# First expert mixture: every product in 64x64 tiles, expert weights in one full-precision part

### Which function is being tuned?

```python
E, H = 8, 256                                   # experts, hidden width; D = 64
logits = xt @ Wr + br
probs = jax.nn.softmax(logits, axis=-1)
top_p, top_idx = jax.lax.top_k(probs, 2)
weights = top_p / top_p.sum(axis=-1, keepdims=True)
xn = (xt - mu) * jax.lax.rsqrt(var + LN_EPS)
xe = xn[None] * ln_g[:, None] + ln_b[:, None]
h = gelu(einsum('end,edh->enh', xe, W1) + b1[:, None])
y = einsum('enh,ehd->end', h, W2) + b2[:, None]
out = sum over the two chosen experts of weight * y
```

### Which lines change?

All products of the first mixture address the array in tiles of 64 rows and 64 columns, four of which cover it.

- `hidden`: each product of 128 output rows becomes two of 64.
- `outputs`: the 128 contracted rows are split in two halves. A step's four sums run in two phases (`part` 0 and 1); in phase 0 the first sequence takes the upper rows and the second the lower, in phase 1 crosswise. `m_part` orders the phases. For the last two steps, which have no first layer beside them, `last_outputs` keeps 128x64 tiles.
- `weights`: the transposed token weights stand in rows 0 to 7 (first sequence) and 64 to 71 (second) of a new fp32 tile `WG`, unrounded; the spreading is four fp32 products of 64x64 instead of two of 128x128 in the rounded format.
- `both_turned` transposes each sequence's weights to its own partitions (two small matmuls for one), ScalarE copies one half, VectorE the other.
- `SEL` halves in size, with one ScalarE copy less in an earlier phase; GpSimd clears `WG` as well.

```diff
-    for e in range(2 * E0):
+    for e in range(E0):
         for row in (e, 32 + e):
             c[row, C_SEL + e * D:C_SEL + (e + 1) * D] = 1.0
+        for row in (e, D + e):
+            c[row, C_SEL + (E0 + e) * D:C_SEL + (E0 + e + 1) * D] = 1.0
...
                     for o, half in enumerate(HALVES):
-                        last = nc.tensor.matmul(PS[:, HIDDEN + 2 * (j % 2) + o, 0:NP], MF[half, j * 128:(j + 1) * 128],
-                                                XM[half, p, :], start=True, stop=True)
+                        for c in range(2):
+                            w = j * 128 + c * D
+                            last = nc.tensor.matmul(PS[c * D:(c + 1) * D, HIDDEN + 2 * (j % 2) + o, 0:NP], MF[half, w:w + D],
+                                                    XM[half, p, :], start=True, stop=True)
                     last.then_inc(sem("m_h"), 1)
 
                 def weights(s, t):
                     p, q = divmod(t, PAIRS)
-                    need(pe, ("m_wb", t), ("r_low", BP))
+                    need(pe, ("m_wb", t), ("r_high", BP), ("r_low", BP))
+                    for o, half in enumerate(HALVES):
+                        for c in range(2):
+                            w = C_SEL + (E0 + 2 * q + c) * D
+                            last = nc.tensor.matmul(PS[c * D:(c + 1) * D, GATE + o, 0:NP], CO[half, w:w + D], WG[half, p, :],
+                                                    start=True, stop=True)
+                    last.then_inc(sem("m_w"), 1)
+
+                def outputs(t, part):
+
+                    p, q = divmod(t, PAIRS)
+                    if part == 0:
+                        need(pe, ("m_yw", t), ("m_g", 2 * E0 * p + 4 * q + 4))
+                    else:
+                        need(pe, ("m_part", t + 1))
+                    for k in range(2):
+                        for o in range(2):
+                            rows = HALVES[(o + part) % 2]
+                            for c in range(2):
+                                g = 4 * q + 2 * c + k
+                                last = nc.tensor.matmul(PS[c * D:(c + 1) * D, OUT + o, 0:NP],
+                                                        WI[rows, X_F2 + g * D:X_F2 + (g + 1) * D], GE[rows, ring(p, g), o, :],
+                                                        start=part == k == 0, stop=part == k == 1, skip_group_check=True)
+                    last.then_inc(sem("m_y" if part else "m_part"), 1)
...
+                def both_turned(p, bank):
                     for o in range(2):
-                        r = 4 * o + q
-                        last = nc.tensor.matmul(PS[:, GATE + o, 0:NP], SEL[:, r * 128:(r + 1) * 128], WT[:, p, :],
-                                                start=True, stop=True)
-                    last.then_inc(sem("m_w"), 1)
-
-                def outputs(t, o):
-                    p, q = divmod(t, PAIRS)
-                    if o == 0:
-                        need(pe, ("m_yw", t), ("m_g", 2 * E0 * p + 4 * q + 4))
-                    for k in range(2):
-                        for c in range(2):
-                            g = 4 * q + 2 * c + k
-                            last = nc.tensor.matmul(PS[c * D:(c + 1) * D, OUT + o, 0:NP],
-                                                    WI[:, X_F2 + g * D:X_F2 + (g + 1) * D], GE[:, ring(p, g), o, :],
-                                                    start=k == 0, stop=k == 1)
-                    if o == 1:
-                        last.then_inc(sem("m_y"), 1)
+                        for g in range(NT):
+                            c = ((p * NT + g) * 2 + o) * E0
+                            last = nc.tensor.matmul(PS[o * D:o * D + E0, bank, tiles(g)], WR[:, c:c + E0], ident[0:TT, 0:TT],
+                                                    start=True, stop=True, skip_group_check=True)
+                    return last
...
-                        outputs(t, 0)
+                        if s < STEPS:
+                            outputs(t, 0)
+                        else:
+                            last_outputs(t)
                     if s < STEPS:
                         for k in range(2, 4):
                             hidden(s // PAIRS, 4 * (s % PAIRS) + k)
-                    if s >= LAG:
-                        outputs(t, 1)
+                        if s >= LAG:
+                            outputs(t, 1)
...
-                            need(act, ("r_turned", p + 1), ("clear", 1))
-                            high_weights(p, E0, 4 + p).then_inc(sem("r_high"), 1)
+                            need(act, ("r_turned", p + 1), ("clear", 2))
+                            nc.scalar.copy(WG[0:E0, p, :], PS[0:E0, 4 + p, 0:NP]).then_inc(sem("r_high"), 1)
...
-                    need(dve, ("r_high", p + 1))
-                    low_weights(p, E0, 4 + p).then_inc(sem("r_low"), 1)
+                    need(dve, ("r_turned", p + 1), ("clear", 2), ("r_high", p + 1))
+                    v.tensor_copy(WG[D:D + E0, p, :], PS[D:D + E0, 4 + p, 0:NP]).then_inc(sem("r_low"), 1)
```

More of the change, by code:

```diff
@@ L146, in program @@
         WL = sb("WL", [128, Y_W], F32R)
-        SEL = sb("SEL", [128, E0 * 128], F32R)
+        SEL = sb("SEL", [128, E0 * D], F32R)
         RC = sb("RC", [NL, 1])
@@ L1172, in _ @@
                 FIRST = {1: query, 4: exps3, 7: lambda b: exps1(b, 0), 8: lambda b: exps1(b, 1), 9: turned3, 10: weighed}
-                PREPARED = {1: (8,), 3: (9,), 4: (0, 10), 7: (1,), 8: (2,), 9: (3, 4), 10: (5,), 11: (6, 7)}
+                PREPARED = {1: (8,), 4: (0, 10), 7: (1,), 8: (2,), 9: (3, 4), 10: (5,), 11: (6, 7)}
                 def prepared(e):
@@ L1185, in prepared @@
                     else:
-                        half = (e - E0) * E0 * D
-                        nc.scalar.copy(SEL[:, half:half + E0 * D], CO[:, C_SEL + half:C_SEL + half + E0 * D])
+                        nc.scalar.copy(SEL[:, :], CO[:, C_SEL:C_SEL + E0 * D])
                 def opened(b):
@@ L1596, in program @@
         WT = sb("WT", [128, BP, NP], F32R)
+        WG = sb("WG", [128, BP, NP])
         NK = 288
@@ new lines, in last_outputs @@
+                def last_outputs(t):
+                    p, q = divmod(t, PAIRS)
+                    need(pe, ("m_yw", t), ("m_g", 2 * E0 * p + 4 * q + 4))
+                    for k in range(2):
+                        for o in range(2):
+                            for c in range(2):
+                                g = 4 * q + 2 * c + k
+                                last = nc.tensor.matmul(PS[c * D:(c + 1) * D, OUT + o, 0:NP],
+                                                        WI[:, X_F2 + g * D:X_F2 + (g + 1) * D], GE[:, ring(p, g), o, :],
+                                                        start=k == 0, stop=k == 1, skip_group_check=True)
+                    last.then_inc(sem("m_y"), 1)
@@ L1687, in _ @@
                         for p in range(BP):
-                            turned(p, E0, 4 + p).then_inc(sem("r_turned"), 1)
+                            both_turned(p, 4 + p).then_inc(sem("r_turned"), 1)
                     if s < STEPS:
@@ L1838, in _ @@
             def _(pool):
+                nc.gpsimd.memset(WG[:, :, :], 0.0).then_inc(sem("clear"), 1)
                 nc.gpsimd.memset(WT[:, :, :].bitcast(F32), 0.0).then_inc(sem("clear"), 1)
-                pool.wait_ge(sem("clear"), 1)
+                pool.wait_ge(sem("clear"), 2)
                 for p in range(BP - 1):
@@ L1849, in _ @@
                         nc.gpsimd.memset(XK[:, :].bitcast(F32), 0.0).then_inc(sem("clear"), 1)
-                        pool.wait_ge(sem("clear"), 2)
+                        pool.wait_ge(sem("clear"), 3)
                         nc.gpsimd.memset(KA[D:128, :, :, :], 0.25).then_inc(sem("clear"), 1)
-                        pool.wait_ge(sem("clear"), 3)
+                        pool.wait_ge(sem("clear"), 4)
                     if p == 1:
```

### What does the profiler show before the change?

How to read it: one execution, slowest core, us unless ns; L and a number is a source line. 1 busy time by engine, 2 the same in 40 slices (tenths; PEclk the granted TensorE clock), 3 DMA queues, 4 the chain that set the end, 5 groups by cost and what they waited for, 6 DMA issues and landing times. The chain is left out here.

```text
span 699.5 us, 15186 instructions
## 1 busy us (share of the span) xinstructions
PE 657.6 (94%) x6053; PEld 505.3 (72%) x6053; DVE 407.5 (58%) x832; ACT 374.8 (54%) x1033; POOL 229.5 (33%) x204
## 2 busy tenths in 40 slices
PE   9988999999999999999989999689999999999895
PEld 5777788898989898989855555466666666657555
DVE  3557475857585857675742333347777777764331
ACT  4666684747465555565255555235555455546431
POOL 4074444445353535444300451033232222201001
PEclk9999999999999999999999999959999999998999
DMA  8200000000000000000000000000000000000000
GB/s 272 113 2 3 1 1 2 3 1 2 1 2 2 1 2 2 1 2 2 1 1 1 1 1 1 0 1 2 1 1 1 1 0 2 1 0 1 1 17 17
DMA packets 5214, 8.23 MB, mean 12 GB/s; under 512 B 3608, under 2 KB 4120, under 8 KB 4760
## 3 DMA queue, kind: packets, MB, share of 16 engines
q1 hardware_dynamic: 4552, 7.20, 3.2%
q10 hardware_dynamic: 592, 0.07, 0.1%
HBM read 6.71 MB, written 0.55 MB: 10 GB/s over the span
## 5 line engine op out<-in xcount | busy, mean ns | idle before, releaser
L1333 POOL TENSOR_TENSOR STD<-STD,NN 91x492 f32<-91x492 f32 (+1 forms) x96 | 104.2, 1100 | 147.2 <-DVE NN L1486 80.7
L1486 DVE SCALAR_TENSOR_TENSOR NN<-ST,PS 91x492 f32<-91x492 f32 x96 | 62.7, 659 | 54.5 <-PE PS L940 54.2
L940 PE MATMUL PS<-ST 128*91 128x123 f32 x768 | 92.6, 271 | 1.9 <-DVE ST L1495 1.8
L940 PE MATMUL PS<-NN 128*91 128x123 f32 (+1 forms) x768 | 89.8, 267 | 2.1 <-DVE NN L1486 2.1
L940 PEld LDWEIGHTS PS<-ST 128*91 128x91 f32 x768 | 83.5, 159 | 7.3 <-DVE ST L1495 2.7
L940 PEld LDWEIGHTS PS<-NN 128*91 128x91 f32 x768 | 81.1, 159 | 10.2 <-DVE NN L1486 6.6
L1980 PE MATMUL PS<-QR,KA 128*128 128x270 f32 x256 | 71.8, 411 | 0.0
L1495 DVE SCALAR_TENSOR_TENSOR ST<-PS,STD 91x492 f32<-91x492 f32 (+1 forms) x96 | 56.4, 599 | 26.4 <-POOL STD L1333 18.5
L2096 DVE TENSOR_SCALAR CL<-PS,K 128x270 f32<-128x270 f32 x144 | 65.7, 496 | 9.5 <-PE PS L1980 4.1
L1212 ACT ACTIVATE STD<-ST 91x492 f32<-91x492 f32 (+1 forms) x96 | 51.1, 571 | 33.5 <-DVE ST L1495 33.4
L2037 ACT ACTIVATE EX<-CL,NG 128x540 f32<-128x540 f32 x64 | 46.8, 743 | 32.7 <-DVE CL L2096 32.6
(11 more groups left out here) (347 smaller groups left out, 1211.4 us busy)
## 6 DMA issues: line engine op xcount, KB each, us to landing
TP<-taps SPq DMA_DIRECT2D x1, 1204.0 KB, 15.7
MA<-mat SPq DMA_DIRECT2D x1, 1120.0 KB, 7.4
MF<-mat SPq DMA_DIRECT2D x1, 1024.0 KB, 12.7
WI<-wide SPq DMA_DIRECT2D x1, 902.0 KB, 8.9
CO<-const SPq DMA_DIRECT2D x1, 512.0 KB, 15.1
MQ<-mat SPq DMA_DIRECT2D x1, 512.0 KB, 15.9
out<-OS SPq DMA_DIRECT2D x8, 45.0 KB
XA<-xpatch SPq DMA_DIRECT2D x1, 256.0 KB, 3.1
```

The source lines that it names most:

```text
L940: last = nc.tensor.matmul(PS[0:NL, PINV + q, h % 4 * SW + c0:(h % 4 + 1) * SW], x[:, h, 0:NL], x[:, h, c0:SW], start=True, stop=True)
L1333: nc.gpsimd.tensor_tensor(TD[:, 4 * q:4 * q + 4, c0:SW], SA[:, 4 * q:4 * q + 4, c0:SW], NN[0:NL, 4 * q:4 * q + 4, c0:SW], ALU.subtract).th ...
L1486: v.scalar_tensor_tensor(out=NN[0:NL, own, :], in0=ST[0:NL, b % 2, own, :], scalar=N_S, in1=heads4(PS[0:NL, PINV + q, 0:4 * SW]), op0=ALU. ...
```

### How fast was the old version?

| what | before |
|---|---|
| executions, us | 701.5, 703.7, 717.6 |
| median, us | 703.7 |
| span of the profiled execution, us | 699.5 |
| TensorE matmul busy, us (share of the span) | 657.6 (94%) |
| VectorE busy, us | 407.5 (58%) |
| ScalarE busy, us | 374.8 (54%) |
| the first mixture, from its first to its last second-layer product, us in the span | 357 to 443 |
| TensorE busy of 25 us, in 375 to 400 and in 400 to 425 | 25.0 and 25.0 |
| granted clock in both stretches | 1.00 |

### What happened to the run time?

Faster: a run takes 0.81% less time than it did.

| what | before | after |
|---|---|---|
| median of all 20 executions each, us | 704.74 | 702.44 |
| the faster executions of each, after / before (95% interval) | | 0.9919 (0.9899 to 0.9939) |
| span of the profiled execution, us | 699.5 | 697.0 |
| first mixture, first first-layer product to the start of the experts' last sum, us | 356.90 to 443.22 = 86.32 | 358.87 to 438.86 = 79.99 |

The kernel became 0.8% faster, about 5.7 us of 704. The two medians differ by less, because ten of the 20 executions after (nine of them at a mean granted clock of 0.926 to 0.964, where the others had 0.971 to 0.979) and five of the 20 before were slower ones, which the ratio leaves out; why there were more of them after is not known.

A forecast was written before the change was run, and what follows sets the result against it. TensorE was taken to bound the changed stretch. Fourteen steps saving 0.57 us each give 8.0, normalisation pieces take back 1.5, the rest about cancels: -6.5 us, 703.7 to 697 us, range 690.5 to 703.5.

The forecast's parts named there:

- the once-paid 0.17 us of a stage: TensorE's output stages in mid-mixture: sixteen matmuls took 1.97 us, eight 1.07; 0.225 per two concurrent matmuls, 0.17 paid once.
- four 64x64 tiles run at once: Mixture step on TensorE: the work must run four tiles at once, eighteen passes of 0.225 us, a floor of 4.05 us.
- The strongest objection: Mixture step: doubled loads and matmuls do not fit; 72 matmuls at 0.064 us are 4.6 us, nearly no gain.
- Expert weights in full precision: Mixture step's spreading of weights: two of the eighteen passes of four, each 0.225 us.
- The sum of the fourteen steps: First mixture: 0.57 us saved per step gives 8.0 over fourteen steps, before 1.5 is taken back for normalisation pieces.
- a loss of 0.01 per pass: Mixture step on TensorE: some 0.01 us lost per pass lifts the 4.05 us floor to 4.23.
- nine times 0.17 us: Nine of the fourteen steps still switch for a normalisation piece, taking back about 0.17 us each, 1.5.
- about cancel: The last two steps, the prologue's missing copy and the extra small transposes: together about no net time.

### Why was the prediction right?

The main cause: TensorE paid 0.16 to 0.19 us, by the mean of a kernel's borders, wherever two neighbouring stages had different tile shapes, five times a step, and with one shape it pays nothing (passes start 0.228 us apart across the borders too). Call a pass the matmul instructions that run at once in different tiles. Inside every stage of the two layers, before and after, a pass takes 0.228 us; the last one ahead of a change takes about 0.10 us more, and the first one behind it 0.05 us more with weights of 64 columns and 0.10 with weights of 128. The five changes came to about 0.91 us a step, of which the spreading in full precision takes back 0.22. A step without a normalisation piece went from 4.79 to 4.10 us at full granted clock, the mixture from 86.32 to 79.99 us, and the kernel to 0.9919 of before (0.9899 to 0.9939). With the first layer alone put back to 64x128, the step took 4.82 us and the kernel 1.0045 of before, although second layer and spreading still ran in 64x64; with the second layer alone put back to 128x64, 4.72 us and 1.0037 (1.0 to 1.0073). One layer of two in another shape gives the whole gain back, which a gain that belonged to each stage could not do.

- **That the once-paid 0.17 us of a stage is the price of a switch of tile shape.** Right. The prediction had read 0.17 us as a once-paid part from 16 second-layer matmuls in 1.97 us against 8 in 1.07; its sum takes that back for each normalisation piece for which the stages switch, and counts none between stages of one shape. The runs: 0.18 for a change of columns alone (64x128 beside 64x64), 0.16 for a change of rows alone (128x64 beside 64x64). Around a 128x128 spreading between 64x64 stages, two changes cost 4.25 - (4.09 - 0.45 + 0.23) = 0.38, 0.19 each, with an estimate of 0.23 us for the two products themselves: at full granted clock a rounded product of 270 columns is followed by the next after 0.12 us (472.88 to 473.00 before, in layer 1's attention). The traces show it on the queue of weight loads too: weight loads stop 0.35 to 0.41 us ahead of the change (0.15 behind the rounded spreading), and begin only with the new stage's products (before: the loads at 402.67 us, the products at 402.68). What holds them back is not shown.
- **That four 64x64 tiles run at once.** Right: 16 instructions in 0.91 us, 0.228 us for four at a time, as for two at a time; the prediction's 0.225 for two came from the difference of two stages. The strongest objection, that twice the loads and matmuls would not fit (0.064 us per matmul, 4.6 us a step), did not come: 0.91 / 16 = 0.057 us per matmul with its load. The objection took its rate from attention's 32-column products (1.03 / 16 = 0.064), but that figure held a shape change too: three of their four passes start 0.23 us apart, and the last, ahead of a 128x64 stage, takes 0.34.
- **Expert weights in full precision.** Right that they come at no cost in the steps: four fp32 products in the common shape take 0.45 us, two in the rounded format with their own shape 0.44, but these lengthen the stages beside them. With the rounded spreading put back alone a step took 4.25 us. The dearer transposes (below) use most of that up: with the rounded spreading the mixture was 0.44 us longer, and the executions do not resolve it (0.9929 of before against 0.9919).
- **The sum of the fourteen steps, forecast as 6.5 us less.** Too small: they took 71.11 us before (364.59 to 435.70) and 63.41 after (367.58 to 430.99), 7.70 less. A plain step saved 0.69 and not 0.57, since 4.23 us had a loss of 0.01 per pass that the trace shows as 0.003. For normalisation pieces the prediction took back nine times 0.17 us, 1.5. No run shows 0.17 us as the price of a piece. It is seven pieces among the fourteen steps, the other two being in the two steps of lag at the end, and they took back 1.8: 0.20 to 0.23 for four of them, 0.31 to 0.34 for the three that add up experts in 128x64. These had one border of shapes before, as the stages had without them, and have two now.
- **That the last two steps, the copy left out ahead of the mixture and the small transposes "about cancel".** Wrong: they cost 1.4 us. The transposes took 2.12 us instead of 1.03, with the steps ahead of them 1.02 in all, and the two lag steps, which go from 64x64 spreading to 128x64 outputs, 0.35 (435.70 to 443.22 against 430.99 to 438.86). So 7.70 - 1.02 - 0.35 = 6.33. What the missing copy gave is not shown. The two errors nearly offset each other: 6.7 us were forecast for the kernel and 5.7 measured, as close as that in part by luck.
- **The clock, not forecast.** In the profiled execution the span fell by 2.5 us only, as the granted clock was 0.57 over 347 to 351 us (1.00 before), ahead of the mixture, and fell again at 446 instead of about 452 us behind it. At the same mean granted clock of 0.979 the spans differ by 6.0 to 6.8 us, what the mixture saves. The first dip does not come from the change: the kernel before with only the first layer's products in 64x64 tiles, whose code up to there is that of before, has it too (granted clock 0.60 in those 4 us). The fall behind the mixture went with the mixture's end: at about 446 us in the two profiled executions whose mixture ended at 439, at 449 to 453 in the four where it ended at 443 to 446. That it follows from the shorter mixture is possible and was not tested.

### What carries over to other kernels?

Where short TensorE stages alternate, give them all one tile shape, even if a stage must then issue twice the matmuls: here a change of shape cost 0.16 to 0.19 us, as much as a fifth of a stage, and twice the instructions in 64x64 tiles cost nothing in the steps. What counts is how many changes are left: the first layer converted alone left all five and did not move the kernel's time (0.9998 of before), one layer of two put back left four and undid the gain, and the spreading put back left two and kept most of it (0.9929 against 0.9919). Find the cost by comparing start-to-start times of a stage of n and of 2n matmuls, and look for idle time on the weight loads' queue ahead of each stage.

### What did the runs show of the hardware that was not expected?

- Changing the number of columns alone is as dear as changing the number of rows: 0.18 and 0.16 us per change. In these traces the price goes with the width of the weights that come in. The last pass ahead of a change takes 0.32 to 0.34 us instead of 0.228 at every border of the two layers' stages; the first one behind it takes 0.28 with weights of 64 columns, be they 64 or 128 rows high, and 0.33 with weights of 128 columns.
- Matmuls and loads of 64x64 tiles keep up with four tiles at once: 16 matmuls and 16 loads of 64 columns in 0.91 us. Loads overlapped running products in the same rows. In the kernel after, the four products of a pass of 64x64 tiles start at 405.16 to 405.18 us, so do four loads of 0.13 us each for the next pass, and its products start at 405.38. In the kernel before, where products and loads are both 128 rows high, two products start at 401.89 and 401.90, two loads of 0.14 us at 401.90, and the next products at 402.12.
- 24 small fp32 products (90 rows, 8 columns of weights, 90 of data; two instructions each) took 2.12 us, 0.088 us each, where 12 transposes of double width took 1.03, 0.086 each. The form changed there as well as the width, but layer 1's 12 transposes of 8 columns also took 1.03 us (648.76 to 649.79 before): halving the width of so small a product saved nothing.
